# Keys, values, masked product, attention sum and gelu output kept in PSUM in place, in a post-norm block of attention and mixture of experts

**Profiler page.** One profiled execution on the slowest core, in us unless ns is written; L12 is line 12 of the kernel. 1 busy time (PEld: TensorE's weight loads), 2 busy tenths in 40 slices (PEclk: granted clock), 3 DMA queues, 4 the chain that ended last, 5 costly groups with the idle time before them and its releaser, 6 DMA issues.

```text
span 695.0 us, 11325 instructions
## 1 busy us (share of the span) xinstructions
PE 668.3 (96%) x3049; PEld 544.8 (78%) x3049; DVE 581.2 (84%) x1253; ACT 425.6 (61%) x867; POOL 475.3 (68%) x287
## 2 busy tenths in 40 slices
PE   6797999999999999999999999999999999999995
PEld 6676878888788878878788887888788887888883
DVE  5878997899879997889969997789978997786665
ACT  4255657566765667564775667665765667655563
POOL 4555867667776776658675786668676686677782
PEclk7889999999999999999999999999999999999998
DMA  6430000000010000000001000100001000000000
GB/s 219 126 91 8 1 17 1 1 1 0 1 31 2 0 1 1 31 1 0 1 0 31 0 0 0 31 2 0 1 0 31 0 0 0 16 1 1 0 16 16
DMA packets 7156, 11.88 MB, mean 17 GB/s; under 512 B 576, under 2 KB 4672, under 8 KB 7104
## 3 DMA queue, kind: packets, MB, share of 16 engines
q1 hardware_dynamic: 6816, 11.04, 5.0%
q10 hardware_dynamic: 288, 0.30, 0.2%
HBM read 9.25 MB, written 2.10 MB: 16 GB/s over the span
## 4 chain that ended last, share of the span: by engine, by line
PE 78%; POOL 7%; DVE 7%; issue 5%; ACT 1%; DMA 1%; POOLq 0%; SPq 0%; ACTq 0%; DVEq 0%
PE y_ps L332 8%; PE y_ps L330 8%; PE y_ps L331 8%; POOL work L805 7%; PE gate_ps L331 7%; PE gate_ps L330 7%; PE gate_ps L332 7%; PE up_ps L330 7%; PE up_ps L332 7%; PE up_ps L331 7%; PE a_ps L330 2%; PE a_ps L332 2%; PE a_ps L331 2%; DMA xt<-x_t_in 1%; PE a_ps L404 1%
## 5 line engine op out<-in xcount | busy, mean ns | idle before, releaser
L805 POOL TENSOR_TENSOR work<-work,comb 128x512 f32<-128x512 f32 x255 | 429.6, 1692 | 178.8 <-DVE work L886 175.1
L586 ACT ACTIVATE work<-gate_ps 128x512 f32<-128x512 f32 x248 | 148.9, 601 | 140.1 <-PE gate_ps L332 137.7
L886 DVE TENSOR_TENSOR work<-work,up_ps 128x512 f32<-128x512 f32 x248 | 169.0, 682 | 66.7 <-ACT work L586 62.5
L901 DVE TENSOR_TENSOR hid_lo<-work,hid_hi 128x512 fp32r<-128x512 f32 x264 | 201.9, 765 | 0.1
L596 ACT CAST hid_hi<-work 128x512 fp32r<-128x512 f32 x264 | 162.7, 616 | 10.5 <-POOL work L805 8.7
L330 PE MATMUL y_ps<-hid_hi,moe_hi 128*128 128x512 f32 x264 | 105.1, 398 | 0.5 <-ACT hid_hi L596 0.3
L332 PE MATMUL y_ps<-hid_hi,moe_lo 128*128 128x512 f32 x264 | 104.2, 395 | 0.0
L331 PE MATMUL y_ps<-hid_lo,moe_hi 128*128 128x512 f32 x264 | 103.3, 391 | 0.0
L330 PE MATMUL gate_ps<-xn_hi,moe_hi 128*128 128x512 f32 x248 | 98.9, 399 | 0.0
L331 PE MATMUL gate_ps<-xn_lo,moe_hi 128*128 128x512 f32 x248 | 98.2, 396 | 0.0
L330 PE MATMUL up_ps<-xn_hi,moe_hi 128*128 128x512 f32 x248 | 97.9, 395 | 0.0
(11 more groups left out here) (180 smaller groups left out, 878.5 us busy)
## 6 DMA issues: line engine op xcount, KB each, us to landing
work<-moe_w_in SPq DMA_DIRECT2D x9, 704.0 KB, 4.3
xt<-x_t_in SPq DMA_DIRECT2D x8, 256.0 KB, 2.7
out<-z_out SPq DMA_DIRECT2D x8, 256.0 KB, 2.2
shared<-proj_in SPq DMA_DIRECT2D x1, 352.0 KB, 3.1
row<-rows_in ACTq DMA_DIRECT2D x1, 288.0 KB, 6.2
col<-cols_in ACTq DMA_DIRECT2D x1, 7.0 KB, 3.3
```

The lines of the kernel that those rows point to most:

```text
L586: act.activation(silu[step % S], banks(side, step)[0][:, :], ACT.Silu)\
L805: pool.tensor_tensor(hid[k], hid[k], comb[:, :], ALU.mult).then_inc(s_scaled, 1)
L886: dve.tensor_tensor(hid[slot(side, step)], silu[step % S], banks(side, step)[1][:, :], ALU.mult).then_inc(s_prod, 1)
L901: dve.tensor_tensor(hid_lo[step % S][:, :], hid[k], hid_hi[k][:, :], ALU.subtract)\
```

**Old kernel.**

- time, median of 3: 694.98 us (693.93 to 696.25)
- the profiled execution: its time, its span: 696.78 us, 695.0 us
- TensorE matmuls busy: 668.3 us (96%)
- VectorE busy: 581.2 us (84%)
- GpSimd busy: 475.3 us (68%)
- ScalarE busy: 425.6 us (61%)
- TensorE share of the chain that ended last: 78%
- mean granted TensorE clock: 0.982 of full speed

**Computes.**

```python
# x: (8, 512, 128); one batch is 512 tokens x 128 channels; 16 heads of 8 channels
q, k, v = heads(x @ qkv_w.T + qkv_b)
k, v = layernorm8(k) * kn_g + kn_b, layernorm8(v) * vn_g + vn_b    # over the 8 channels of a head
kv = einsum('bhqd,bhqe->bhde', k, v) / Q * temperature + attn_bias
att = einsum('bhqd,bhde->bhqe', q, kv) + x
h = gelu(att @ p1_w.T + p1_b)
x1 = layernorm(x + h @ p2_w.T + p2_b + x)
# mixture of experts: 64 experts of width 64, 4 of 8 groups, then 6 experts a token, and a shared one
comb = top6(sigmoid(x1 @ gate_w.T) + gate_bias, groups)            # weights, normalised
y = shared(x1) + sum_e comb[e] * (silu(x1 @ eg_w[e].T) * (x1 @ eu_w[e].T)) @ ed_w[e].T
out = layernorm(x1 + y)
```

**Change tried.** Five intermediate tensors move from SBUF to PSUM. The keys and values with their bias stay in A[0] and A[1], are normalised there, and their high and low parts are read from there; the masked product kvm lies in the last 128 columns of A[0], the attention sum att in A[1], the gelu output ffn in A[2]. The low part of the keys and values was half GpSimd's and half VectorE's; both halves are VectorE's now, after steps 9 and 10. The low part of the query is taken after step 4 and not 10 (in the start, before the constants and not after the masked product), since the square roots' scratch room moves to A[2]; roots and normalising move one step back. At step 18 TensorE's gate product waits for the low part of kvm and its up product for the low part of att, where the gate product waited for att.

```diff
-        kv_room = sb("kv_room", [P, NT * 2 * C])
-        kv = kv_room[:, :].rearrange("p (t c) -> p t c", c=2 * C)
-        cen = kv_room[:, 0:T]
-        xn_tok = kv_room[:, T:2 * T].rearrange("p (t c) -> p t c", c=C)
+        cen = sb("cen", [P, T])
+        xn_tok = sb("xn_tok", [P, NT, C])
...
-        att, ffn = shared[:, 0:T], shared[:, T:2 * T]
+        kv = [A[i][:, :].rearrange("p (t c) -> p t c", t=2) for i in range(2)]
+        kvm = A[0][:, T - P:T]
+        att, ffn = A[1][:, :], A[2][:, :]
...
-            split_kn_0=(8, BEHIND), split_kn_1=(9, BEHIND), split_kvm=(13, AMID),
+            split_kn_0=(9, BEHIND), split_kn_1=(10, BEHIND), split_kvm=(13, AMID),
...
-        POOL_AT = dict(
-            rest_kn=(8, BEHIND))
...
-            sum_squares_0=(3, BEHIND), sum_squares_1=(3, BEHIND), normalise_kv_0=(7, BEHIND),
-            normalise_kv_1=(8, BEHIND), rest_kn=(9, BEHIND), rest_q=(10, BEHIND),
+            sum_squares_0=(3, BEHIND), sum_squares_1=(3, BEHIND), rest_q=(4, BEHIND),
+            normalise_kv_0=(8, BEHIND), normalise_kv_1=(9, BEHIND), rest_kn_0=(9, BEHIND),
+            rest_kn_1=(10, BEHIND),
...
-        KV_ROOTS = {(4, BEHIND): (0, 2), (5, BEHIND): (3, 5), (6, BEHIND): (6, 8),
-                    (7, BEHIND): (9, 10)}
+        KV_ROOTS = {(5, BEHIND): (0, 2), (6, BEHIND): (3, 5), (7, BEHIND): (6, 8),
+                    (8, BEHIND): (9, 10)}
...
                 elif step in SPARE and not last:
-                    pe.wait_ge(s["att"], b + 2)
+                    pe.wait_ge(s["kvmlo"], b + 2)
...
+                elif step > 0 and not last:
+                    pe.wait_ge(s["attlo"], b + 2)
...
-                pe.wait_ge(s["knlo_p"], n + 1)
-                pe.wait_ge(s["knlo_v"], n + 1)
+                pe.wait_ge(s["knlo"], 2 * n + 2)
...
-            def rest_kn(n):
-                pool.wait_ge(s["knhi"], 2 * n + 1)
-                t = slice(0, 2)
-                rest(kn_part(t, 1), halves(t), kn_part(t, 0), s["knlo_p"])
...
-                dve.tensor_tensor(kv[:, t, :], A[half][:, :].rearrange("p (t c) -> p t c", t=2),
-                                  b_kv.unsqueeze(1).to_broadcast([P, 2, 2 * C]), ALU.add)\
-                    .then_inc(s["kvb"], 1)
+                dve.tensor_tensor(kv[half], kv[half], b_kv.unsqueeze(1)
+                                  .to_broadcast([P, 2, 2 * C]), ALU.add).then_inc(s["kvb"], 1)
...
-            def rest_kn(n):
-                dve.wait_ge(s["knhi"], 2 * n + 2)
-                t = slice(2, 4)
-                dve.tensor_tensor(kn_part(t, 1), halves(t), kn_part(t, 0), ALU.subtract)\
-                    .then_inc(s["knlo_v"], 1)
+            def rest_kn(n, half):
+                dve.wait_ge(s["knhi"], 2 * n + half + 1)
+                dve.tensor_tensor(kn_part(half, 1), halves(half), kn_part(half, 0), ALU.subtract)\
+                    .then_inc(s["knlo"], 1)
...
-            rest_kn(0)
+            rest_kn(0, 0)
+            rest_kn(0, 1)
+            rest_q(0)
...
             rest_kvm(0)
-            rest_q(0)
             add_x(0)
```

More of the change, by code:

```diff
@@ L139, in post_ln_block @@
         k_tot = sb("k_tot", [P, 1])
-        w1, w2, w3, kvm = [sb(f"w{i}", [P, P]) for i in range(4)]
+        w1, w2, w3 = [sb(f"w{i}", [P, P]) for i in range(3)]
         by_k, by_v = [shared[:, 2 * i * P:2 * (i + 1) * P].rearrange("p (a c) -> p a c", a=2)
@@ L190, in post_ln_block @@
         s_phi, s_plo, s_pc = sem("proj_hi_ready"), sem("proj_lo_ready"), sem("proj_centred")
-        names = ("xhi xlo kvp kvb qp qhi qlo ksq ksum kn knhi knlo_p knlo_v ktv kt1 kt2 kt3 kt4 "
+        names = ("xhi xlo kvp kvb qp qhi qlo ksq ksum kn knhi knlo ktv kt1 kt2 kt3 kt4 "
                  "kt5 kt6 ktot kvm kvmhi kvmlo attp att atthi attlo p1p ffn ffnhi ffnlo p2p "
@@ L248, in scaled_done, with halves, kn_part @@
             return b * (NS - 1) + step
[L250 to L256, removed]
+        def halves(half):
+            return A[half][:, :].rearrange("p (t a c) -> p t a c", t=2, a=2)
+        def kn_part(half, part):
+            two = kn[:, 2 * half:2 * half + 2, :].rearrange("p t (a w) -> p t a w", a=2)
             return two[:, :, :, part * C:(part + 1) * C]
@@ L639, in square_kv @@
                 act.wait_ge(s["kvb"], 2 * n + half + 1)
-                t = slice(2 * half, 2 * half + 2)
-                act.activation(kv_sq[:, t, :], kv[:, t, :], ACT.Square).then_inc(s["ksq"], 1)
+                act.activation(kv_sq[:, 2 * half:2 * half + 2, :], kv[half], ACT.Square)\
+                    .then_inc(s["ksq"], 1)
             def split_kn(n, half):
                 act.wait_ge(s["kn"], 2 * n + half + 1)
-                t = slice(2 * half, 2 * half + 2)
-                act.copy(kn_part(t, 0), halves(t)).then_inc(s["knhi"], 1)
+                act.copy(kn_part(half, 0), halves(half)).then_inc(s["knhi"], 1)
             def split_kvm(n):
                 act.wait_ge(s["kvm"], n + 1)
-                act.copy(kvm_hi[:, :], kvm[:, :]).then_inc(s["kvmhi"], 1)
+                act.copy(kvm_hi[:, :], kvm).then_inc(s["kvmhi"], 1)
             def split_att(n):
@@ L661, in take_cen @@
                 act.wait_ge(s["p2p"], n + 1)
-                act.activation(cen, A[0][:, :], ACT.Identity, bias=b_2c[:, :])\
+                act.activation(cen[:, :], A[0][:, :], ACT.Identity, bias=b_2c[:, :])\
                     .then_inc(s["cen"], 1)
@@ L808, in rest @@
                 pool.tensor_tensor(out, whole, hi, ALU.subtract).then_inc(done, 1)
-            def rest_kn(n):
-                pool.wait_ge(s["knhi"], 2 * n + 1)
-                t = slice(0, 2)
-                rest(kn_part(t, 1), halves(t), kn_part(t, 0), s["knlo_p"])
             def batch(b, side, first, last):
-                n = b + 1
                 for step in range(NS):
@@ L820, in batch @@
                         scale(b, side, step)
[L821 to L824, removed]
             def rest_piece(k):
@@ L902, in hidden_lo @@
                     .then_inc(s_hlo, 1)
-            kv_rs = A[0][:, NK:2 * NK]
             def rest_x(n):
@@ L958, in ln_rsqrt, with kv_rstds @@
                 rsqrt(call, c, C, room, rs[:, c], begin, end)
-            def kv_rstds(n, begin, end):
+            def kv_rstds(n, begin, end, room):
                 if begin == 0:
                     dve.wait_ge(s["ksum"], 2 * n + 2)
-                rsqrt(2 * n, KV, HD, A[0], kv_rs, begin, end)
+                    if room is not gate_ps[0]:
+                        dve.wait_ge(s["qlo"], n + 1)
+                rsqrt(2 * n, KV, HD, room, rs[:, KV], begin, end)
             def ln_rstds(n, first, last, begin, end):
@@ L977, in normalise_kv @@
                 dve.wait_ge(s_newton, roots_done(2 * n))
-                t = slice(2 * half, 2 * half + 2)
-                view = kv[:, t, :].rearrange("p t (g d) -> p (t g) d", d=HD)
-                r = kv_rs[:, 4 * half * NH:4 * (half + 1) * NH].unsqueeze(2)
+                view = kv[half].rearrange("p t (g d) -> p (t g) d", d=HD)
+                r = rs[:, 4 * half * NH:4 * (half + 1) * NH].unsqueeze(2)
                 dve.tensor_tensor(view, view, r.to_broadcast([P, 4 * NH, HD]), ALU.mult)\
                     .then_inc(s["kn"], 1)
-            def rest_kn(n):
-                dve.wait_ge(s["knhi"], 2 * n + 2)
-                t = slice(2, 4)
-                dve.tensor_tensor(kn_part(t, 1), halves(t), kn_part(t, 0), ALU.subtract)\
-                    .then_inc(s["knlo_v"], 1)
+            def rest_kn(n, half):
+                dve.wait_ge(s["knhi"], 2 * n + half + 1)
+                dve.tensor_tensor(kn_part(half, 1), halves(half), kn_part(half, 0), ALU.subtract)\
+                    .then_inc(s["knlo"], 1)
             def scale_ktv(n):
@@ L1018, in add_ktv @@
                 dve.wait_ge(s["kt6"], n + 1)
-                dve.tensor_tensor(kvm[:, :], w2[:, :], w3[:, :], ALU.add).then_inc(s["kvm"], 1)
+                dve.tensor_tensor(kvm, w2[:, :], w3[:, :], ALU.add).then_inc(s["kvm"], 1)
             def rest_kvm(n):
                 dve.wait_ge(s["kvmhi"], n + 1)
-                dve.tensor_tensor(kvm_lo[:, :], kvm[:, :], kvm_hi[:, :], ALU.subtract)\
+                dve.tensor_tensor(kvm_lo[:, :], kvm, kvm_hi[:, :], ALU.subtract)\
                     .then_inc(s["kvmlo"], 1)
@@ L1140, in between @@
                 if here in KV_ROOTS:
-                    kv_rstds(n, *KV_ROOTS[here])
+                    kv_rstds(n, *KV_ROOTS[here], A[2])
                 if DVE_AT["normalise_kv_0"] == here:
@@ L1145, in between @@
                     normalise_kv(n, 1)
-                if DVE_AT["rest_kn"] == here:
-                    rest_kn(n)
+                if DVE_AT["rest_kn_0"] == here:
+                    rest_kn(n, 0)
+                if DVE_AT["rest_kn_1"] == here:
+                    rest_kn(n, 1)
                 if DVE_AT["rest_q"] == here:
@@ L1250, in _ @@
             sum_squares(0, 1)
-            kv_rstds(0, 0, NEWTON - 1)
```

(1 more changed line is left out.)

**Effect.** New time over old: 0.9857, so faster.

The kernel after takes 684.32 us (683.98 to 685.71), the one before 694.45 in the same comparison. The ratio is 0.9857, 95% interval 0.9835 to 0.9879, so about 10 us less. The profiled execution has a span of 683.9 us, where the one before had 695.0: the spans differ by 11.1 us, a microsecond more than the medians, and what follows splits the 11.1.

The account below looks back on a forecast made before the run. The prediction took TensorE to bound the eight batches, so time could be won only in its waits and in the start before the loop. Sum: 695.0 - 3.5 + 0.5 - 3 = 689.0 us, range 684.5 to 692.8.

Parts of the forecast that it names:

- The batches: In the eight batches, TensorE's 3.7 us of issue waits are really VectorE's and should go: about -3.5 us.
- A late low part of the keys: In the batches, the keys' low part ends later, at about 324.4 us, at worst some tenths late in seven: +0.5.
- My strongest way to slower: Keys' low part 1.5 us late in each of seven batches (+10), start gives only 1: about 700; slower 0.04.
- The start: Before the loop, low part from PSUM takes 1.3 us, query's rest leaves the chain: -3 (between -1 and -6).
- the clock: In the start, ten idle matmuls took 4.47 us, about 2.3 at full clock; their fixed number holds back the rest.

**Why the prediction was right in kind and too small in size.**

The prediction was 689.0 us with a range of 684.5 to 692.8, counted from a kernel before of 695.0. Measured are 684.32, just under the range's lower end, beside 694.45 for the kernel before; as a change this is -10.1 us, where -6.0 was forecast and the range gives -10.5 to -2.2. The direction and both places of the gain (TensorE's waits in the batches, and the start) were right. All three terms of the sum were too cautious. They are judged below on the two profiled executions, which differ by 11.1 us.

The main cause of the outcome is the place of operands of VectorE. Every product needs the low part of its operand, which is the operand less its high part, a subtraction of VectorE; TensorE waited for some of these. One with both sources in SBUF was held up until GpSimd's operation was done (1.76 us for 128x512), and with one source in PSUM it was not (0.68 to 0.69). With nothing but the attention sum att moved to PSUM the kernel before took 690.18 us and not 695.37, half of the gain. The page "SBUF — State Buffer" of the Trainium skill, section "Who interferes with whom", says that a VectorE instruction with two SBUF inputs contends with a GpSimd instruction that reads SBUF, and that one with at most one does not, outside the modes in which VectorE uses two ports; by these durations of subtractions the traces agree. A cast with one source, in SBUF, was held too (2.41 us); in which mode it ran no trace shows.

**The batches: predicted -3.5, measured -5.3.** The prediction took the low part of att for what TensorE waits for before project_1 (the product of att and the next weights). That held: with att alone in PSUM the seven batches that carry the next one's attention took 547.5 us and not 552.7, and with att alone put back in SBUF the kernel after took 689.97 us, with 3.6 of the 5.7 us lost in the batches. What was mis-sized is the price of one wait. I took the idle time that the profile lists before the matmuls (3.7 us over the span). The seven waits before project_1 list 3.5 us, but the seven stretches from attend (the product of query and masked product) to project_1 shrank by 4.9 us, from 43.9 to 39.0. One took 6.15 us with 0.41 us listed idle or 6.45 with 0.66, against 5.53 to 5.58 without a wait, so each wait cost 0.16 to 0.26 us more than listed. The rows show why: without a wait these matmuls last 0.40 us each but start 0.23 us apart (487.30 and 487.54 in the kernel after), so idle time counted from the end of the one before leaves out 0.17 us; and behind a wait the next one starts 0.31 us later (491.24 and 491.55 with att back in SBUF). A batch with one wait of 0.41 us takes 79.0 us and one without 78.35. The other four tensors add next to nothing to att here (547.4 us for the seven batches). They remove the waits before attend (0.9 us listed with att alone in PSUM), but in one batch a wait of 0.37 us for the low part of the next input is new, and that batch is 0.64 us longer.

**A late low part of the keys: predicted +0.5, measured 0.** I had it end at about 324.4 us, 0.2 ahead of its matmuls; my own terms (322.5, later by 2.1 and 0.6, sooner by 1.0) give 324.2 or less. In the sixth batch it ends at 473.21 us and they begin at 473.85, 0.6 us behind it. The risk was real: with the keys and values back in SBUF, the order unchanged, the matmuls waited 1.3 to 1.4 us in each of seven batches and the kernel took 700.34 us. My strongest way to slower, that the low part comes 1.5 us late in each of seven batches, had made about 700 with this mechanism; that it met the number is in part luck, since the normalising was held up there too. Its condition, that the operations keep their SBUF durations, is not that of the change.

**The start: predicted -3, measured -5.6.** In the start GpSimd takes the low part of the expert weights, piece by piece, beside the attention of the first batch, and TensorE fills its gaps with a fixed number of idle matmuls. I expected VectorE's constants to be caught by such a piece instead of the keys' low part. Two of them were: a cast, 2.41 us up to 21.4 us, and the first of the mask's constants, 1.46 us up to 24.89. But both halves of the low part ran between them, beside GpSimd's next piece, so that the keys' matmuls began 1.05 us sooner (at 23.28 us). Attend began 3.27 us sooner, for two reasons that the rows show. First, the masked product was ready 2.5 us sooner (28.71 and 31.23 us). It follows the first of the mask's constants by 3.8 us in both kernels, and that one ended 0.15 us behind GpSimd's pieces in both; GpSimd's pieces ended at 24.73 and not 27.27 us, since before, 1.28 us of waiting and 1.21 us of work for its half of the keys' low part stood in front of the last two. So here the work taken off GpSimd counts. The place in PSUM is needed for it as well: with keys and values in SBUF the normalising was held to 21.1 us, ScalarE's casts waited with it, and GpSimd's last piece ended at 26.36 us. Second, the query's rest (0.74 us) no longer stands between the masked product and attend.

The step that failed most is the clock, where the prediction said that the fixed idle matmuls hold back the rest of the start's gain. I knew that ten idle matmuls after the 3.02 us idle time took 4.47 us, which is the 1.2 GHz level (granted clock 0.50), and named 2.3 at full clock, but did not count on getting that back. With 0.89 us of idle time the clock stayed at 1.00, the ten took 2.44 us, and attend to project_1 took 3.15 us and not 5.68: 2.5 of the 5.6 us. More idle matmuls alone, which kept the clock at 1.00 with att still in SBUF, gave 1.5 of that. The page "TensorE: Matmul & The Clock Gate" of the Trainium skill, section "What's actually happening", gives 1.2 GHz for an idle engine and 2.4 GHz for a busy one; both levels are seen here.

The clock and att's place go together in the start. In the kernel before, with att alone in PSUM the way from the keys' matmuls (the keys-by-values product) to the end of the start stayed at 38.97 us (38.92 before), since the slow idle matmuls covered the low part. With 27 idle matmuls in place of 16 before attend and nothing else changed, it took 1.6 us less and left a wait of 0.92 us for att's low part. In the kernel after, taking att out of PSUM lost 2.0 us of it. And with keys and values in SBUF, TensorE idled 2.83 us before attend, the clock fell to 0.50 again, and the gain of the start from the keys' matmuls on was gone.

What stays open: the parts of the start are read from the rows, and neither the sooner query's rest nor the work taken from GpSimd was tried alone. The start also differs between executions up to the keys' matmuls (24.33, 23.08 and 22.71 us in three kernels whose code is the same up to there), so kernels are compared from there on; the 1.05 us ahead of that stand only because the keys' projection began at 9.13 and 9.11 us in this pair.

**What to carry to other kernels.**

Where VectorE and GpSimd work side by side, look for VectorE operations with two SBUF sources whose duration is far over that of the same shape with a PSUM source, and for those on which TensorE waits. Where a bank is free, leaving such an intermediate where the matmul put it can be worth more than its size suggests: one tensor gave 5.2 us of 695 here. Price a wait of TensorE from the length of the stretch with and without it, not from the listed idle time. In a start filled with idle matmuls, read the clock behind each gap, since a gap that shrinks can be paid twice. Ask also when the other engine's long operations end: what is held up behind them moves with them.

**What was not expected of the hardware.**

- A blocked subtraction isn't stretched but waits: with both sources in SBUF and GpSimd at work it took 1.76 us and ended 0.56 us behind GpSimd's operation; the same subtraction on the other half, with no GpSimd operation under way, took 0.68. The first of the mask's constants ended 0.14 to 0.16 us behind GpSimd's piece in all six kernels, whether it took 1.46 or 3.31 us.
- A 128x128 cast has one source only, in SBUF like its result, and was held too: 2.41 us where the next took 0.21.
- A cast with its source in PSUM lost speed: the gelu output's high part took 0.69 us from PSUM and 0.43 from SBUF where GpSimd was still (line 1021 after, line 1037 before, in the start). TensorE then waited 0.21 us for the low part behind it, and the rest of the start is 0.2 us longer.
